# Reordering the opening of an attention turn: row transposes and half of the output projection ahead of the transposed maxima, norms ahead of the first maximum, GpSimd's sums last

## What was changed

Four reorderings; no operation is added or removed.

- TensorE: the row transposes and the half of the output projection that uses the first eight heads (`attn_out(0)`) now come ahead of the transposes of the negated maxima; the other half (`attn_out(1)`) follows these. The two halves accumulate in the same PSUM bank, and each waits for its own pair of heads only.
- VectorE: both halves of the router norm's last step come before the first maximum (`score(0, 0)`), where they stood between the first three. In the turns with `lp == 2`, the statistics of the second norm move from between the maxima of steps 4 and 5 to ahead of the first. The logits are read before the last maximum, not after all work of the last heads.
- TensorE, ScalarE: in attention 2 the router's transposes and logits move from steps 6 and 7 to 3 and 5.
- GpSimd: the second norm's power, and the two subtractions of the q and k parts, come ahead of the sums (output bias, output base).

```diff
@@ gpsimd body
                     rstd(1, v_lnr, 5 * k + 5)
+                if lp == 2:
+                    rstd(0, v_lnp, nln(lp, z.n) + 11)
+                if la is not None:
+                    pool.wait_ge(a_split, 2 * q.n + 1)
+                    nc.gpsimd.tensor_tensor(QKFLAT, QKFLAT, QKP[0], ALU.subtract).then_inc(g_split, 1)
+                if la == 0 and not (isinstance(t.n, int) and t.n < 0):
+                    maxima_mask()
+                if la is not None:
+                    pool.wait_ge(a_split, 2 * q.n + 2)
+                    nc.gpsimd.tensor_tensor(QKP[2], QKFLAT, QKP[1], ALU.subtract).then_inc(g_split, 1)
                 if lp == 0:
                     add_output_bias(z, lp)
                 if la in (1, 2):
                     add_output_bias(q, la)
...
-                if la is not None:
-                    pool.wait_ge(a_split, 2 * q.n + 1)
-                    nc.gpsimd.tensor_tensor(QKFLAT, QKFLAT, QKP[0], ALU.subtract).then_inc(g_split, 1)
...
-                if lp == 2:
-                    rstd(0, v_lnp, nln(lp, z.n) + 11)
@@ scalar body
-                        if lr is not None and pr == (3 if lr == 0 else 7):
+                        if lr is not None and pr == (3 if lr == 0 else 4):
                             router_input(routed(lr, t.n - 1), lr)
@@ vector body
+                def read_logits():
+
+                    dve.wait_ge(p_log, k + 1)
+                    nc.vector.tensor_copy(LOG[:, bass.ts(y.batch(lr), TT), :],
+                                          PM[:, 0:TT * NE].rearrange("p (a e) -> p a e", a=TT)).then_inc(v_log, 1)
...
-                score(0, 0)
                 if lr is not None:
                     kept = XN[b % 2]
                     wait(dve, (s_rows1 if lr == 0 else s_rows2)[b % 2], 16 * (b // 2))
-                    norm_apply(rn, 1, kept, routed_rows, 0, powers, v_xr)
+                    for a in range(TT):
+                        norm_apply(rn, 1, kept, routed_rows, a, powers, v_xr)
+                if lp == 2:
+                    rows = normed_rows
+                    st = Steps(dve, v_lnp, nln(lp, z.n) + 6)
+                    st.settle()
+                    for a in range(TT):
+                        norm_stats(st, 0, rows, a)
+                    norm_spread(st, 0)
+                score(0, 0)
                 score(0, 1)
-                if lr is not None:
-                    norm_apply(rn, 1, kept, routed_rows, 1, powers, v_xr)
...
-                if lp == 2:
-                    rows = normed_rows
-                    st = Steps(dve, v_lnp, nln(lp, z.n) + 6)
-                    st.settle()
-                    norm_stats(st, 0, rows, 0)
                 score(4, 1)
...
-                if lp == 2:
-                    norm_stats(st, 0, rows, 1)
                 score(5, 0)
...
-                if lp == 2:
-                    norm_spread(st, 0)
...
+                if lr is not None and ls is not None:
+                    read_logits()
                 score(7, 1)
+                if lr is not None and ls is None:
+                    read_logits()
                 negmax_and_last_heads()
-                if lr is not None:
-                    dve.wait_ge(p_log, k + 1)
-                    nc.vector.tensor_copy(LOG...).then_inc(v_log, 1)
@@ tensor body
+                if la is not None:
...
+                    for ct in range(CT):
+                        for a in range(TT):
+                            ins = nc.tensor.transpose(PS[0][...], XNS[:, a, ct * P:(ct + 1) * P], ident)
+                    ins.then_inc(p_a, 1)
+                def attn_out(i):
+
+                    pe.wait_ge(v_ot, HEAD_STEPS * (t.n - 1) + 5 * (i + 1))
+                    for a in range(TT):
+                        ins = mm(PM[:, a * C:(a + 1) * C], OT[:, i, a * P:(a + 1) * P], WO[lo % 2][:, i, :],
+                                 start=(i == 0 and a == 0), stop=(i == PAIRS - 1), skip_group_check=True)
+                    return ins
+
+                if lo is not None:
+                    wait(pe, v_log, routed_before(t))
+                    attn_out(0)
                 if lc is not None:
                     pe.wait_ge(v_nm, 6 * (t.n + 1))
                     alone(pe)
                     for a in range(TT):
                         ins = nc.tensor.transpose(nm_bf[:, a * P:(a + 1) * P],
                                                   NMP[:, a, :, :].rearrange("p i h -> p (i h)"), identb)
                     ins.then_inc(p_nm, 1)
...
                 if lo is not None:
-                    wait(pe, v_log, routed_before(t))
-                    pe.wait_ge(v_ot, HEAD_STEPS * t.n)
-                    for a in range(TT):
-                        for i in range(PAIRS):
-                            ins = mm(PM[:, a * C:(a + 1) * C], OT[:, i, a * P:(a + 1) * P], WO[lo % 2][:, i, :],
-                                     start=(i == 0), stop=(i == PAIRS - 1))
-                    ins.then_inc(p_wo, 1)
+                    attn_out(1).then_inc(p_wo, 1)
...
-                        if lr is not None and pr == (2 if lr == 0 else 6):
+                        if lr is not None and pr == (2 if lr == 0 else 3):
                             router_turn(y, lr)
-                        if lr is not None and pr == (4 if lr == 0 else 7):
+                        if lr is not None and pr == (4 if lr == 0 else 5):
                             router_logits(y, lr)
```

More of the change, by code:

```diff
@@ L1226, in body @@
                     turn_group(3)
+                if lr is not None and ls is not None:
+                    read_logits()
                 score(7, 1)
+                if lr is not None and ls is None:
+                    read_logits()
                 negmax_and_last_heads()
-                if lr is not None:
-                    dve.wait_ge(p_log, k + 1)
-                    nc.vector.tensor_copy(LOG[:, bass.ts(y.batch(lr), TT), :],
-                                          PM[:, 0:TT * NE].rearrange("p (a e) -> p a e", a=TT)).then_inc(v_log, 1)
                 if la is not None:
@@ L1541, in body @@
                 projected = None if la is None else 3 * q.n
-                if lc is not None:
-                    pe.wait_ge(v_nm, 6 * (t.n + 1))
-                    alone(pe)
-                    for a in range(TT):
-                        ins = nc.tensor.transpose(nm_bf[:, a * P:(a + 1) * P],
-                                                  NMP[:, a, :, :].rearrange("p i h -> p (i h)"), identb)
-                    ins.then_inc(p_nm, 1)
                 if la is not None:
@@ L1560, in body @@
                     ins.then_inc(p_a, 1)
+                def attn_out(i):
[4 more added lines that the diff above has]
+                    return ins
                 if lo is not None:
                     wait(pe, v_log, routed_before(t))
-                    pe.wait_ge(v_ot, HEAD_STEPS * t.n)
+                    attn_out(0)
+                if lc is not None:
+                    pe.wait_ge(v_nm, 6 * (t.n + 1))
+                    alone(pe)
                     for a in range(TT):
-                        for i in range(PAIRS):
-                            ins = mm(PM[:, a * C:(a + 1) * C], OT[:, i, a * P:(a + 1) * P], WO[lo % 2][:, i, :],
-                                     start=(i == 0), stop=(i == PAIRS - 1))
-                    ins.then_inc(p_wo, 1)
+                        ins = nc.tensor.transpose(nm_bf[:, a * P:(a + 1) * P],
+                                                  NMP[:, a, :, :].rearrange("p i h -> p (i h)"), identb)
+                    ins.then_inc(p_nm, 1)
+                if lo is not None:
+                    attn_out(1).then_inc(p_wo, 1)
                 if la is not None:
```

## The program it belongs to

```python
# x: (8, 256, 256); ctx_1024: (8, 256, 256)
x = x + L0_xattn(_layernorm(x), ctx_1024, mask)         # softmax(q k^T / 4, masked) v, then @ Wo + bo
x = x + L0_ffn(_layernorm(x))                           # each expert takes its top 64 rows of a batch, gelu
x = x + L1_xattn(_layernorm(x), ctx_1024, time_decay)   # scores minus time_decay * |i - j|
h = L1_ln1(x);  x = x + self_attention(h)               # q, k, v of h
h = L1_ln2(x);  x = x + moe(h)                          # two experts of eight for each row, relu
```

## Where the time went without the edit

| what | value |
|---|---|
| median of 3 runs | 1261.94 us (1261.63 to 1263.83) |
| the profiled execution | 1263.43 us, span in the profile 1261.2 us |
| mean granted TensorE clock | 0.942 |
| PE (TensorE matmul) busy | 1081.6 us, 86% |
| DVE (VectorE) busy | 606.8 us, 48% |
| ACT (ScalarE) busy | 416.8 us, 33% |
| POOL (GpSimd) busy | 404.6 us, 32% |
| chain that ended last | PE 66%, DVE 18%, issue 7%, ACT 3%, DMA 3% |

### One profiled run, no edit

The page is one execution under the profiler, slowest core; times in us unless marked ns, Lnnn a source line. Parts: engine busy times, 40 slices in busy tenths (PEclk is TensorE's granted clock), DMA queues, the critical chain, the costliest instruction groups (busy, mean ns, idle before and its releaser), DMA issues.

```text
span 1261.2 us, 18537 instructions
## 1 busy us (share of the span) xinstructions
PE 1081.6 (86%) x6594; PEld 731.2 (58%) x6616; DVE 606.8 (48%) x2176; ACT 416.8 (33%) x576; POOL 404.6 (32%) x352
## 2 busy tenths in 40 slices
PE   3689998846999999989999999888888279999995
PEld 3355555423666688846666666555654136666665
DVE  4577887654000001277777776788875711111111
ACT  2154433322222211424443344554454032222220
POOL 5244432005044444432111222333220151344433
PEclk9699999876999999979999999999998589999998
DMA  6834454242144433363444332334444031433421
GB/s 178 194 90 117 130 133 124 91 137 68 46 136 155 143 125 105 111 174 86 110 105 107 86 78 76 77 119 129 124 111 151 25 100 61 148 127 119 133 82 39
DMA packets 94640, 140.29 MB, mean 111 GB/s; under 512 B 17560, under 2 KB 74719, under 8 KB 94548
## 3 DMA queue, kind: packets, MB, share of 16 engines
q1 hardware_dynamic: 85332, 114.52, 31.9%
q0 software_dynamic: 9216, 24.58, 6.2%
HBM read 103.41 MB, written 35.66 MB: 110 GB/s over the span
## 4 chain that ended last, share of the span: by engine, by line
PE 66%; DVE 18%; issue 7%; ACT 3%; DMA 3%; POOL 1%; SPq 1%; POOLq 0%; DVEq 0%; ACTq 0%
PE PTT L1676 18%; PE PS L1691 8%; PE PO L1533 7%; PE PS L1474 6%; DVE JUNK L1169 5%; PE PTT L1518 4%; PE PM L1691 4%; PE PO L1691 4%; PE PS L1497 3%; PE PM L1566 3%; DVE MX L1164 2%; DVE YALL L1047 2%; ACT XINT L870 2%; PE PS L1482 2%; PE PTT L1523 2%
## 5 line engine op out<-in xcount | busy, mean ns | idle before, releaser
L870 ACT ACTIVATE XINT<-PTT 128x1024 f32<-128x1024 f32 x192 | 192.2, 1025 | 113.3 <-PE PTT L1518 78.1
L1676 PE MATMUL PTT<-YALL,WREG 128*128 128x512 f32 (+1 forms) x576 | 225.8, 551 | 3.7 <-issue 2.9
L1497 PE MATMUL PS<-STK 96*128 96x256 bf16 x768 | 143.1, 287 | 51.9 <-DVE MX L1169 26.7
L1676 PEld LDWEIGHTS PTT<-YALL,WREG 128*128 128x128 f32 x576 | 110.3, 192 | 110.8 <-issue 106.9
L649 POOL TENSOR_TENSOR RSTD<-VE,POWH 128x2 f32<-128x2 f32 x48 | 34.4, 716 | 388.3 <-DVE VE L1010 388.0
L1518 PE MATMUL PTT<-STK 99*128 99x256 bf16 (+1 forms) x768 | 137.4, 276 | 21.4 <-ACT XINT L870 11.6
L1497 PEld LDWEIGHTS PS<-STK 96*128 96x128 bf16 x768 | 56.4, 99 | 136.2 <-DVE MX L1169 60.7
L1691 PE MATMUL PS<-WREG,STK 128*128 128x256 f32 x512 | 113.0, 379 | 0.0
L1169 DVE CUSTOM_DVE_ANT_0 JUNK<-PS,XINT 128x256 bf16<-128x256 f32 x256 | 94.5, 418 | 33.0 <-PE PS L1497 31.6
L1169 DVE CUSTOM_DVE_ANT_0 JUNK<-PS,YALL 128x256 bf16<-128x256 f32 x256 | 94.0, 418 | 30.1 <-issue 21.2
L1691 PEld LDWEIGHTS PS<-WREG,STK 128*128 128x128 f32 x512 | 97.3, 190 | 18.3 <-issue 5.7
(11 more groups left out here) (195 smaller groups left out, 1614.2 us busy)
## 6 DMA issues: line engine op xcount, KB each, us to landing
WREG<-in_w SPq DMA_DIRECT2D x32, 1024.0 KB, 6.1
query_key_parts<-QKP SPq DMA_DIRECT2D x24, 768.0 KB, 3.7
STK<-query_key_parts SPq DMA_DIRECT2D x96, 192.0 KB, 3.5
STK<-query_key_parts SPq DMA_DIRECT2D x96, 128.0 KB, 3.5
STK<-query_key_parts SPq DMA_DIRECT2D x96, 64.0 KB, 3.7
YALL<-in_ctxT SPq DMA_DIRECT2D x16, 256.0 KB, 4.5
WQKV<-in_wqkv SPq DMA_DIRECT2D x3, 768.0 KB, 5.4
Xall<-in_x SPq DMA_DIRECT2D x8, 256.0 KB, 6.7
```

What stands on the lines that cost most here:

```text
L870: nc.scalar.activation(PT[pr % 4].rearrange("p h a t -> p (h a t)"), PTT[pr % 2][:, :, :].rearrange("p h k -> p (h k)"), ACT.Exp).then_inc ...
L1497: ins = mm(bk[:, h * T:(h + 1) * T], QS[q.par][0:KSTK, 2 * hp + h, a * P:(a + 1) * P], KS[q.par][0:KSTK, 2 * hp + h, :], start=True, stop= ...
L1676: ins = mm(PTT[k % 4 // 2][:, k % 2, 0:cols.stop - cols.start], W1[par][:, c, f * P:(f + 1) * P], ZT[par][:, c, cols], start=(c == 0), sto ...
```

## Forecast, written ahead of the run

The prediction took TensorE to set the pace in the turns, stalling at the opening and for maxima that free the score banks. Its sum was 1262 - 11 - 2 - 4 + 2 = 1247 us, range 1240 to 1256.

## Timing with the edit

New time over old: 0.9953, so close to no change.

The changed kernel takes 1258.61 us (median of 17 runs, 1252.29 to 1261.74); the kernel before, timed beside it, 1264.14 us (17 runs, 1260.97 to 1265.51). The ratio is 0.9953, 95% interval 0.994 to 0.9965: about 6 us faster, where 15 us were forecast, and outside the range of 1240 to 1256 us.

What follows compares the result with a forecast made beforehand.

Steps and rivals of the forecast that it cites:

- The cover at the opening: TensorE's opening: about 1.4 us of transposes and half projection cover waits for VectorE's split maxima; 11 of 14.3 us gained.
- The logits: TensorE's opening: of the two waits for the logits copy, 2 of 2.7 us gained.
- VectorE's norms: Before VectorE's first maximum: router step takes 0.4 us, not 1.22; 4 of 40 us of waits for maxima gained.
- The cost of the later maxima: Openings where TensorE didn't wait: transposed maxima come up to 1.4 us later; about 2 us lost.

## Review

### Why the prediction had the direction right and the size wrong

**Main cause.** (Turns are counted from 0: 0 to 7 are attention 0, 8 to 15 attention 1, 16 to 23 attention 2. Turns 6, 7, 22 and 23 project no rows. Half clock is the lower of TensorE's two levels.) The waits at the opening went away as forecast, and in the profiled executions the full turns of attentions 0 and 1 gave about 12 us. Most of it was lost in places for which the forecast had set only 2 us against the gain: the entry into attention 1 (3.3 us longer) and the last turns of attentions 0 and 2 (3.3 us), with more time at TensorE's lower clock there and in the experts. With GpSimd's bias sum early again at the entry, and the order of before in the turns that project no rows, the kernel took 1249.0 us (0.9877 of before, interval 0.9852 to 0.9901). With the change everywhere it took 1258.6 us (0.9953, interval 0.994 to 0.9965). So these few turns held 9 to 10 us, the whole shortfall against the forecast. Part of that is traced to a wait: about 2 us at the entry (with the sum's late place) and about 2 us behind ScalarE (with the router's early copy). The rest goes with TensorE's granted clock, and why that fell is open.

The parts of the change don't add up. All of it but the new opening made the kernel slower, 1272.1 us (1.0066); with the opening added it took 1258.6 us, so the opening is worth 14 us there, as much as the whole forecast. The opening and the earlier router steps and logits, without the new places of VectorE's norms and GpSimd's sums, gave 1259.7 us (0.996).

**The cover at the opening** (forecast: 11 of 14.3 us, from 1.4 us of work put where TensorE waited 0.91 us). Right for the waits: those for the split maxima fell to 2.1 us, and turns 1 to 5 take 26.33 us instead of 27.25, which is the 0.91 us. Two of the waits only changed their name. In turns 7 and 23, which project no rows, TensorE waited 2.6 and 1.5 us for the split maxima before and 1.2 and 0.9 us after, but for the DMA behind them 0 and 1.1 us before and 2.0 and 1.9 us after. In attention 2's full turns TensorE waited for nothing at the opening before. There the cover only pays for what the other parts brought: with these and the old opening, such a turn at full clock took 25.8 us and had a wait of 0.4 to 0.5 us for the split maxima, with the new one 25.3 us.

**The logits** (forecast: 2 of 2.7 us). The wait went from 2.7 to 1.9 us, in four places instead of two. With the logits read early but the output projection undivided, TensorE waited 3.8 us at the same two places for the last heads: the logits were not the only thing that came late there.

**VectorE's norms** (forecast: 4 of 40 us of waits for maxima). This term failed, though its premise was right: with the router steps ahead of GpSimd's subtraction, the second took its 0.4 us and no longer 1.22 us. The saving did not reach the end. In attention 0 a full turn takes 26.33 us with the norms moved and with the norms left. In attention 2 the waits for maxima fell by 5.5 us (13.8 to 8.3), but the earlier router steps did nearly all of this even with the norms left in place (8.6 us). The same router steps put ScalarE's copy ahead of an exponential, a new wait of TensorE of 0.54 us in each of turns 17 to 22 and of 1.59 us in turn 23, and its waits for ScalarE rose by 3.9 us (11.6 to 15.5). A turn of attention 2 at full clock took 25.7 us before, 25.5 us with the norms left and 25.3 us with all of the change, so the norms themselves are worth 0.2 us in such a turn.

The Trainium skill, in "SBUF — State Buffer", section "Who interferes with whom", says that VectorE and GpSimd share a pair of ports, and that with a VectorE operation in a two-port mode the engine that issues first holds the pair for its whole instruction and blocks the other fully. The traces agree that one waits for the other: a norm step of 0.41 us takes 1.27 to 1.35 us beside a GpSimd sum, and up to 1.76 us beside its subtraction. With GpSimd's order alone put back, both steps met the sums, the first maximum came so late that TensorE waited 2.9 us in each of four turns, and the kernel took 1269.0 us (1.0033). So GpSimd's new order is needed by the norms' new place; the two together bring nothing measurable (0.9953 with both, 0.996 with neither).

**The cost of the later maxima** (forecast: about 2 us, because the transposed maxima would come up to 1.4 us later where TensorE didn't wait). This term named the wrong cost. In the four turns that project no rows, the first shifted score came 3.5 to 4.0 us after the split maxima were ready, and 3.6 to 4.9 us before: it was not late at all. TensorE's half projection fell into the time that VectorE still needed for its last part, and behind that the DMA sets the pace. The Trainium skill, in "DMA: Bandwidth & Descriptors", section "Anatomy of one DMA — SWDGE (gpsimd) path", gives about 2 us of fixed time for a DMA of GpSimd's path, whatever its size. This one is issued by SyncE and moves 24 KB; in turn 22 the trace has 2.68 us. What the last turns lost is the wait behind ScalarE's router copy, and time at half clock. From the opening of turn 6 to the end of attention 0's router the profiled executions took 54.8 us before, 55.4 changed and 52.0 with the order of before in the last turns, with 10.4, 14.5 and 7.8 us at half clock; from turn 22 to the last logits 49.9, 52.6 and 50.1 us, with 13.1, 15.1 and 13.2 us.

**What the forecast had no term for at all.**

- *The entry into attention 1.* There GpSimd's stream also scatters the first experts' rows. With the bias sum last, the sum stood in front of the scatter; the gather behind it started at 531.3 us, and 529.3 us with the sum early, at the same end of the experts. The entry took 44.3 us in the changed kernel, 42.3 with the sum early, 41.0 before. The 1.3 us that are left are not explained.
- *TensorE's clock.* In the profiled executions TensorE stood at the lower of its two levels (1.2 instead of 2.4 GHz) for 164 us in the changed kernel and 148 us before. Up to half of the 16 us more, 8 us, is lost time where TensorE sets the pace (an estimate). In attention 2 the turns with such a stretch took 0.9 to 1.4 us more than the others of 25.3 us. The Trainium skill, in "TensorE: Matmul & The Clock Gate", section "What's actually happening", says that the throttled clock is the default and that activity releases it. The runs show what the clock is worth. The changed kernel's four runs with a mean clock of 0.942 or 0.944 took 1252.3 to 1253.5 us, its eight at 0.934 to 0.937 took 1258.8 to 1261.7 us. The kernel before, in the 25 runs beside the experiments, took 1261.8 to 1267.1 us at 0.942 to 0.944. So at that clock the change brings about 12 us (medians 1264.7 and 1252.8), and at 0.940 or 0.941 about 7 us (1264.4 and 1257.8). The changed kernel is at the low end more often: 9 of its 17 runs lie below 0.939, and 1 of the 25 of before. An estimate from these figures: the clock took 3 to 6 us of the 9.5 us that were missing. The kernel with the entry and the last turns put back ran at 0.942 to 0.947; its four runs up to 0.944 took 1248.0 to 1250.9 us, 1.4 to 5.5 us less than the changed kernel at the same clock.
- *Where it falls.* In turn 6 TensorE fell to the lower level within 4 us of the opening in all five profiled kernels (one execution each) that have half of the projection ahead of the maxima there, the changed one among them, and in none of the three with the maxima first, the one of before among them. The turn took 25.6 to 27.1 us in the five and 24.2 to 25.0 us in the three. With idle matmuls in the waits of five turns of attention 2 none of these had a lower clock, and the whole kernel took 1256.6 us (0.9937), which the intervals don't separate from the change; but five of the seven profiled kernels without this work had only one such stretch there. So what the clock costs is shown, and that the changed kernel meets it more often; by what mechanism the order does this stays open.

### What to carry to other kernels

A reordering that is priced on a steady turn of a software pipeline has to be priced again in its first and last turns: the work that covers a DMA or a copy in the steady turn is missing there, and other streams (here the scatters of the experts) share the engine. Try the old order in those turns: with it, and with the old order at the entry, the gain went from about 6 to 15 us. Before a wait is counted as gained, look at which engine would end it next, and at what an earlier step pushes aside on its own engine: here 5.5 us less waiting for VectorE came with 3.9 us more for ScalarE. And when single parts are measured, measure them with and without the others: the same opening was worth 14 us beside the other reorderings, and with the earlier router steps alone it brought the kernel 5 us.

### What the runs showed of the hardware

- Six matmuls more in a turn of attention 2, placed in TensorE's waits, cost nothing: 25.3 us with and without them, at full clock.
- In one and the same kernel the runs spread over 9.5 us (1252.3 to 1261.7), with the mean granted clock between 0.944 and 0.934. The kernel before spread over 4.5 us in 17 runs, and over 9.5 us (1259.5 to 1269.0) in 11 others, with the clock between 0.946 and 0.937.
- A VectorE norm step of 0.41 us took 1.27 to 1.35 us beside a sum of GpSimd and up to 1.76 us beside its subtraction of 2.13 us.
- A scatter by GpSimd that started 1.1 us later moved the gather behind it by 2.0 us.
